# Third layer norm in pairs of tiles, scaled on ScalarE, with router logits behind the first shared group

### Which function is being tuned?

```python
x = x + ffn(layernorm(x))          # the third norm

def ffn(xt):                       # 512 tokens, 8 experts, top 2, 2 shared experts' worth of rows
    scores = softmax(xt @ gate_w.T)
    _, idx = top_k(scores + gate_bias, 2)
    weights = take_along_axis(scores, idx)
    for e in range(8):
        gate_e = sum(where(idx == e, weights, 0))
        y = y + gate_e * ((silu(xt @ w1[e].T) * (xt @ w3[e].T)) @ w2[e].T)
    z = (silu(xt @ sw1.T) * (xt @ sw3.T)) @ sw2.T
    return y + z
```

### What was edited?

The third norm takes its reciprocal roots two tiles at a time, and ScalarE scales each tile, with bias -mean x root. The four transposed tiles go to banks 4 to 7, and both halves of xe are taken from there; xnT is filled from the same banks afterwards, for the logits alone. The logits stand behind the first shared group, the placement counts behind the third instead of the second. Splitting w3a (`high(1,0,0)`, `low(1,0,0)`) stands earlier on both engines, and the first shared product stands before the softmax on VectorE.

```diff
 # GpSimd
-            for t in range(NT):
-                power(2 * NT + 5 + t, t, 1)
+            for p in range(NT // 2):
+                power(2 * NT + 5 + p, 2 * p, 2)
 # TensorE
-            pe.wait_ge(S["x2_done"], NT * H)
             pe.wait_ge(S["pow_wanted"], 2 * NT + 4)
+            for t in range(NT):
+                pe.wait_ge(S["xn_ready"], 2 * NT + t + 1)
+                for c in range(DC):
+                    last = pe.transpose(bank[4 + t][:, c * P:(c + 1) * P], xn[:, t, c * P:(c + 1) * P], ident)
+                last.then_inc(S["xT_done"], 1)
...
-            for t in range(NT):
-                transpose_tile(2, t)
-                if t >= 1:
-                    route_logits(t - 1)
-            route_logits(NT - 1)
...
             pe.wait_ge(S["xr_lo"], NT)
             shared_up(0, 0)
+            for t in range(NT):
+                route_logits(t)
             shared_up(0, 1)
+            shared_up(0, 2)
...
-            shared_up(0, 2)
             shared_up(0, 3)
 # ScalarE
+                    if pair == 1 and l == NLV - 1:
+                        high(1, 0, 0)
...
-            high(1, 0, 0)
...
-            for t in range(NT):
-                act.wait_ge(S["xn_ready"], 2 * NT + t + 1)
-                store_xnT(2, t)
-                act.wait_ge(S["xnT_ready"], 2 * NT + t + 1)
-                act.activation(xe[:, 0, :, t * P:(t + 1) * P], xnT[:, :, t * P:(t + 1) * P],
-                               ACT.Copy).then_inc(S["xr_hi"], 1)
-            act.wait_ge(S["rexp_wanted"], 1)
-            act.activation(rl, rl, ACT.Exp).then_inc(S["rexp_done"], 1)
+            for p in range(NT // 2):
+                act.wait_ge(S["norm_ready"], p + 1)
+                for t in (2 * p, 2 * p + 1):
+                    act.activation(xn[:, t, :], x[:, t, :], ACT.Identity, bias=nb[:, t:t + 1],
+                                   scale=rq[:, t:t + 1]).then_inc(S["xn_ready"], 1)
+                for t in (2 * p, 2 * p + 1):
+                    act.wait_ge(S["xT_done"], 2 * NT + t + 1)
+                    act.activation(xe[:, 0, :, t * P:(t + 1) * P], bank[4 + t][:, :].rearrange("p (c n) -> p c n", c=DC),
+                                   ACT.Copy).then_inc(S["xr_hi"], 1)
+            for t in range(NT):
+                act.wait_ge(S["xr_lo"], t + 1)
+                act.activation(xnT[:, :, t * P:(t + 1) * P], bank[4 + t][:, :].rearrange("p (c n) -> p c n", c=DC),
+                               ACT.Copy).then_inc(S["xnT_ready"], 1)
...
             for n in range(NSH * FC):
                 silu_of(n, 2 * (n % 2))
+                if n == 0:
+                    act.wait_ge(S["rexp_wanted"], 1)
+                    act.activation(rl, rl, ACT.Exp).then_inc(S["rexp_done"], 1)
 # VectorE
             low(0, 0, 0)
+            low(1, 0, 0)
...
+            def split_low(t):
+                dve.wait_ge(S["xr_hi"], t + 1)
+                xl = xe[:, :, :, t * P:(t + 1) * P]
+                dve.tensor_tensor(xl[:, 1], bank[4 + t][:, :].rearrange("p (c n) -> p c n", c=DC), xl[:, 0].bitcast(F32),
+                                  ALU.subtract).then_inc(S["xr_lo"], 1)
+
+            def end_pair(p):
+                ts = slice(2 * p, 2 * p + 2)
+                rsqrt(rq[:, ts], 2 * p, 2)
+                dve.scalar_tensor_tensor(out=nb[:, ts], in0=mv[:, ts, 0], scalar=-1.0, in1=rq[:, ts], op0=ALU.mult,
+                                         op1=ALU.mult).then_inc(S["norm_ready"], 1)
...
                 add_projected(3, t)
                 dve.wait_ge(S["x2_done"], 3 * NT + t + 1)
-                begin_norm(t)
-                if t >= 1:
-                    end_norm(2, t - 1)
-            end_norm(2, NT - 1)
-            low(1, 0, 0)
-            for t in range(NT):
-                ts = slice(t * P, (t + 1) * P)
-                dve.wait_ge(S["xr_hi"], t + 1)
-                dve.tensor_tensor(xe[:, 1, :, ts], xnT[:, :, ts], xe[:, 0, :, ts].bitcast(F32),
-                                  ALU.subtract).then_inc(S["xr_lo"], 1)
+                do(dve.bn_stats(stats[:, t, :], x[:, t, :]))
+                do(dve.bn_aggr(mv[:, t, :], stats[:, t, :]))
+                if t % 2:
+                    dve.tensor_scalar(rs_in[:, t - 1:t + 1], mv[:, t - 1:t + 1, 1], 1e-5, None,
+                                      ALU.add).then_inc(S["pow_wanted"], 1)
+                if t == 2:
+                    end_pair(0)
+            split_low(0)
+            split_low(1)
+            end_pair(1)
+            split_low(2)
+            split_low(3)
...
             after(dve, dve.tensor_tensor(rl, rl, per_tile(mx), ALU.subtract), S["rexp_wanted"])
+            shared_hidden(0)
...
             after(dve, dve.tensor_tensor(sel, hot[0], hot[1], ALU.add), S["sel_ready"])
-            shared_hidden(0)
```

More of the change, by code:

```diff
@@ L243, in perceiver_block @@
                  "hr_done", "hT_hi", "hT_lo", "ye_done", "y_kept", "acc_done", "c0_ready", "identr_ready",
-                 "rs_ready", "pv_done", "o_kept", "ct_lo", "fir_taps", "fir_done", "fir_kept", "stack_ready")
+                 "rs_ready", "norm_ready", "pv_done", "o_kept", "ct_lo", "fir_taps", "fir_done", "fir_kept", "stack_ready")
         S = {n: sem(n) for n in names}
@@ L908, in store_xnT @@
                     act.wait_ge(S["y_done"], NT)
-                if layer == 2:
-                    act.wait_ge(S["qkv_done"], 3 * H)
                 act.activation(xnT[:, :, t * P:(t + 1) * P], bank[t % 2][:, :].rearrange("p (c n) -> p c n", c=DC),
@@ L1460, in _, with product, shared_hidden @@
                 dve.wait_ge(S["x2_done"], 3 * NT + t + 1)
-                begin_norm(t)
-                if t >= 1:
-                    end_norm(2, t - 1)
-            end_norm(2, NT - 1)
-            low(1, 0, 0)
-            for t in range(NT):
-                ts = slice(t * P, (t + 1) * P)
-                dve.wait_ge(S["xr_hi"], t + 1)
-                dve.tensor_tensor(xe[:, 1, :, ts], xnT[:, :, ts], xe[:, 0, :, ts].bitcast(F32),
-                                  ALU.subtract).then_inc(S["xr_lo"], 1)
+                do(dve.bn_stats(stats[:, t, :], x[:, t, :]))
[10 more added lines that the diff above has]
+            split_low(3)
+            def product(dst, n, b):
+                dve.wait_ge(S["fsilu_done"], n + 1)
+                dve.wait_ge(S["h3_done"], n + 1)
+                dve.tensor_tensor(dst, sil, bank[b][:, :], ALU.mult).then_inc(S["prod_ready"], 1)
+            def shared_hidden(n):
+                product(hTe[n // FC][:, n % FC, :], n, 2 * (n % 2) + 1)
             dve.wait_ge(S["rout_done"], NT)
```

### What did one profiled run look like?

The page is one execution under the profiler, slowest core; times in us unless marked ns, Lnnn a source line. Parts: engine busy times, 40 slices in busy tenths (PEclk is TensorE's granted clock), DMA queues, the critical chain, the costliest instruction groups (busy, mean ns, idle before and its releaser), DMA issues.

```text
span 515.2 us, 8206 instructions
## 1 busy us (share of the span) xinstructions
PE 447.8 (87%) x3200; PEld 310.2 (60%) x3200; DVE 325.2 (63%) x597; ACT 168.7 (33%) x209; POOL 68.0 (13%) x71
## 2 busy tenths in 40 slices
PE   1997997999968979899999599999988999999920
PEld 1962333455553566678884588884456888888710
DVE  5442236357964999996658956214139999999604
ACT  1102111227620011122232230121047878888400
POOL 1000000000003760004632100600000000000033
PEclk9999999899968878999969679999999999999985
DMA  8999809432041423028000200860069999999036
GB/s 324 430 426 427 357 0 407 165 97 67 1 164 32 133 50 118 3 69 343 1 1 3 81 0 1 293 239 1 0 254 377 397 382 408 389 408 374 30 97 188
DMA packets 18068, 97.04 MB, mean 188 GB/s; under 512 B 2817, under 2 KB 4481, under 8 KB 10497
## 3 DMA queue, kind: packets, MB, share of 16 engines
q1 hardware_dynamic: 14880, 81.88, 41.3%
q10 hardware_dynamic: 1872, 10.49, 5.8%
q0 software_dynamic: 1280, 4.20, 2.5%
HBM read 86.07 MB, written 13.63 MB: 194 GB/s over the span
## 4 chain that ended last, share of the span: by engine, by line
PE 75%; DVE 17%; issue 3%; DMA 2%; POOL 1%; ACT 1%; POOLq 0%; SPq 0%; ACTq 0%; DVEq 0%
PE bank L788 33%; PE bank L628 8%; PE bank L569 5%; PE bank L596 5%; PE bank L473 3%; PE bank L503 3%; PE bank L524 3%; DVE part L1273 3%; PE bank L483 3%; DVE ring L1273 3%; PE bank L612 1%; PE bank L758 1%; PE bank L776 1%; PE bank L459 1%; DVE x L1439 1%
## 5 line engine op out<-in xcount | busy, mean ns | idle before, releaser
L569 PE MATMUL bank<-xnT,ring 128*128 128x512 f32 x96 | 45.0, 622 | 0.7 <-ACT xnT L911 0.7
L1273 DVE SCALAR_TENSOR_TENSOR part<-ring,cols,part 128x504 f32<-128x504 f32 (+13 forms) x64 | 43.9, 747 | 0.1
L628 PEld LDWEIGHTS bank<-ring 64*64 64x64 f32 x960 | 36.1, 148 | 9.9 <-issue 9.0
L628 PE MATMUL bank<-ring 64*64 64x64 f32 (+1 forms) x960 | 40.4, 241 | 1.7 <-issue 1.6
L1273 DVE SCALAR_TENSOR_TENSOR ring<-bank,cols,ring 128x504 f32<-128x504 f32 (+2 forms) x36 | 26.4, 734 | 16.6 <-ACT ring L957 15.7
L596 PE MATMUL bank<-early,ring 128*32 128x512 f32 (+15 forms) x512 | 34.3, 414 | 0.0
L401 POOL TENSOR_TENSOR small<-small 128x1 f32<-128x1 f32 (+1 forms) x13 | 12.1, 928 | 161.9 <-DVE small L1160 95.4
L569 PEld LDWEIGHTS bank<-xnT,ring 128*128 128x128 f32 x96 | 18.5, 199 | 22.0 <-issue 20.9
L459 PE MATMUL bank<-consts,part 128*128 128x128 f32 x48 | 11.5, 396 | 21.0 <-DVE part L1166 14.1
L1055 ACT ACTIVATE rows<-bank 128x512 f32<-128x512 f32 x20 | 12.0, 598 | 46.1 <-PE bank L788 46.1
L1018 ACT ACTIVATE ring<-bank 128x256 f32<-128x256 f32 x20 | 7.7, 384 | 49.4 <-PE bank L628 48.9
(11 more groups left out here) (216 smaller groups left out, 941.4 us busy)
## 6 DMA issues: line engine op xcount, KB each, us to landing
early<-wffn_in SPq DMA_DIRECT2D x21, 1024.0 KB, 8.4
ring<-ctxT_in SPq DMA_DIRECT2D x4, 2048.0 KB, 27.4
ring<-ctx_in SPq DMA_DIRECT2D x4, 2048.0 KB, 31.8
raw1b<-wffn_in SPq DMA_DIRECT2D x7, 1024.0 KB, 10.6
raw3b<-wffn_in SPq DMA_DIRECT2D x7, 1024.0 KB, 7.5
raw2b<-wffn_in SPq DMA_DIRECT2D x7, 1024.0 KB, 9.0
ring<-firw_in SPq DMA_DIRECT2D x4, 1024.0 KB, 5.8
ring<-wqkv_in SPq DMA_DIRECT2D x1, 3072.0 KB, 12.8
```

What stands on the lines that cost most here:

```text
L569: last = pe.matmul(bank[5 + g % 3][:, :], wqkv[:, j, c, h * P:(h + 1) * P], xnT[:, c, :], start=(c == 0), stop=(c == DC - 1))
L628: last = pe.matmul(dst[s, d], left[s, L * t:L * (t + 1)], right(s, t), start=True, stop=True)
L1273: return dve.scalar_tensor_tensor(out=d, in0=s, scalar=w, in1=d, op0=ALU.mult, op1=ALU.add)
```

### What were the times without the change?

| what | value |
|---|---|
| runs | 518.63, 518.69, 516.26 us |
| median | 518.63 us |
| profiled execution, its own time | 517.0 us |
| its span in the trace | 515.2 us |
| mean granted TensorE clock | 0.927 |
| PE busy | 447.8 us (87%) |
| DVE busy | 325.2 us (63%) |
| ACT busy | 168.7 us (33%) |
| chain that ended last | PE 75%, DVE 17%, issue 3%, DMA 2% |

### What happened to the run time?

Slower: a run takes 0.63% more time than it did.

| | before | changed |
|---|---|---|
| median of 22 runs | 518.72 us | 521.16 us |
| lowest to highest | 514.47 to 524.52 | 516.96 to 523.53 |
| profiled execution, its own time | 517.0 us | 520.28 us |
| its span | 515.2 us | 518.5 us |
| mean granted TensorE clock | 0.927 | 0.928 |

The ratio of the changed kernel to the kernel before is 1.0063, with a 95% interval of 1.0039 to 1.0087: about 3.3 us slower. The two medians are only 2.4 us apart: runs over 1.5% above the fastest of their kernel are left out of the ratio, and these are five of the 22 before (523.29 to 524.52 us) and none of the changed kernel's.

What follows compares the result with a forecast made beforehand. TensorE was taken to bound the kernel around the change, except in one gap. The shorter gap's -3.6 us, logits' +3.7, a further +0.1 and a stall's +0.5 made +0.7 us: 519.2 us, range 516.3 to 522.3.

Steps and rivals of the forecast that it cites:

- The shorter gap: Between the output projections and the shared products on TensorE: less VectorE work lets the shared products begin 3.6 us sooner.
- The scaling on ScalarE: In the gap ahead of the shared products: ScalarE scales a tile of the third norm in 0.6 us.
- The split of w3a: On VectorE: this 2.28 us split leaves the gap ahead of the shared products for an earlier pause.
- The logits row: On TensorE behind 24 shared products: all 32 router-logit matmuls cost about 3.7 us at full clock.
- The rise of the clock: In the first shared group: TensorE's clock rises 3.6 us into the products, as before, now at 299.4 us.
- The step that failed: After the clock's rise: logits priced at full clock, about 3.7 us, ending at 306.7 against 306.5 before; no later fall counted.
- The wait for the fourth group's cover: After the placement counts: one shared group, 5.6 us, covers a 5.2 us slot chain and 0.7 us product; stall about 0.5.
- a late rise as a danger of the clock: At the shared products: a clock staying low until 306 us or beyond costs 2 to 4 us.
- The way to the other side: Ahead of the shared products: scattered transposes hasten the clock's rise to 297, saving one to two us more, giving 517.5 us.

### Why the prediction had the side right and the size too small

The forecast was 519.2 us with a gain of 3.6 us in the gap given back, for +0.7 us in all. The measured median was 521.16 against 518.72, and the ratio 1.0063 (1.0039 to 1.0087), about +3.3 us. The time lies in the range of 516.3 to 522.3, but "slower by over 0.5%", where the ratio lies, had been given 0.23 and "within 0.5%", which its interval still touches, 0.61.

**The main cause.** Before the change, the 32 narrow router-logit matmuls ran on TensorE while VectorE was still splitting operands for the shared groups. They took about 7 us there at the low clock, but without them the shared products could have begun only 2.05 us sooner. The change puts them behind the first shared group, where nothing hides them. In the profiled executions they then take 4.1 us bare, and TensorE's clock falls to 0.5 while they run, which makes the next group 2.7 us longer (8.16 against 5.45 us). That is 6.8 us against 3.2 us won in the gap. With a later wait of 0.8 us and 0.5 us won in two other groups, the stretch up to the fifth shared group is 3.85 us longer. Two runs show the cause. With the logits alone moved in the kernel before, the time was 522.16 us against 518.34, ratio 1.0102 (1.0047 to 1.0156). With three quarters of the logit matmuls left out of the changed kernel, it took 515.23 us against 518.34, ratio 0.9937 (0.9891 to 0.9983): with the row cut, the loss turns into a gain. The profile of that kernel shows the row at 0.8 us and no fall behind it, but not the whole gain, as a late rise and a fall further on cost it about 3 us.

**The shorter gap: right, but credited to the wrong parts.** Forecast 3.6 us, measured 3.24 (15.72 us from the first addition of head 3's projection to the first shared product, against 18.96). The scaling on ScalarE was put at 0.6 us a tile. It took 0.81:

```profile
L1042 ACT ACTIVATE part<-x,small x4: 799/806/812, 284.7 to 290.6; 128x512 f32<-128x512 f32 x4
```

This row of the changed kernel is one line's instructions: count, then shortest, median and longest in ns. The Trainium skill, page "ScalarE: Activation LUTs", section "What ACT_TABLE_LOAD costs", gives 186 ns + 0.833 ns per element, and about 93 ns more for each operand that is a pointer to one value per partition. With two such operands and 512 elements that is an estimate of 798 ns, and the trace agrees. More telling is that with only the logits moved, and every scaling, root and split as before, the shared products started 16.91 us from the same point. So 2.05 of the 3.24 us come from taking the logits out of the gap; pairs, ScalarE and the earlier split of w3a, added to that, bring the other 1.2 us. The forecast named only VectorE's savings as the source of the gain. The split of w3a did fall into a pause, as forecast: from the start of the last attention products (TensorE) to head 0's first addition passed 3.5 us, against 4.0 before.

**The logits row: right in size.** Forecast 3.7 us at full clock, measured 3.5 in two kernels that had it wholly at full clock, and 4.1 where the clock fell inside it. The price came from a row of eight matmuls with one column each (0.79 us), which is luck that held: eight of the logits, with eight columns each, took 0.81.

**The rise of the clock: right here, but not to be relied on.** Forecast 3.6 us into the shared products, as before (3.8 by the granted clock of 0.93 in the microsecond from 303); measured 2.9. In two other kernels with the same work up to there, it came 6.2 us in, and the first group took 8.5 instead of 6.9 us. The Trainium skill, page "TensorE: Matmul & The Clock Gate", section "What's actually happening", says that the window in which activity is watched is free-running and is not reset when the kernel starts, so that the point of the rise varies by 500 ns either way. The traces agree that it varies, but here by more: the same products met the rise 2.9 and 6.2 us in, and the measurement decides.

**The step that failed: "at full clock" for all that follows the rise.** The sum took the second group at 5.4 us, with the clock up for good. In all three traces where the full row began at full clock (the changed kernel, the same with the placement counts put back behind the second shared group, and the kernel before with only the logits moved), the clock fell in the row or about 1 us behind it; the next group took 7.1 to 8.2 us, 1.7 to 2.7 us more. With the logits ahead, at the low clock throughout, there was no fall, but the row took 6.9 us. With a quarter of them there was none in or behind the row either. The prediction counted only a late rise as a danger of the clock, at 2 to 4 us; the danger came from a fall instead.

**The wait for the fourth group's cover: right.** Forecast about 0.5 us (its own terms, 5.2 + 0.7 - 5.6, give 0.3), measured 0.76. With the counts put back behind the second group it was gone.

**The way to the other side did not come.** It had the scattered transposes hasten the clock's rise. Counted from the first addition of head 3's projection, the clock rose 18.6 us in, against 22.7 before. Of these 4.1 us, 3.2 are just the earlier start of the products; the other 0.9 is less than the rise varied between kernels with the same work ahead of it (2.9 and 6.2 us in), and the fall took back more.

**What stays open.** The split between the bare row (3.5 to 4.1 us) and the fall (1.7 to 2.7 us) is read from one profile of each kernel, and how often each fall comes in other executions was not measured. That it varies is likely: over the changed kernel's 22 runs the span goes from 515.1 us at a mean granted clock of 0.934 to 521.7 us at 0.918. That rows of narrow matmuls bring the falls rests on where the falls came, and why one row meets a fall and another does not is not shown. The changed profile also has a fall in the routed part, 1.6 us long in effect, which the profile of before lacks; it is in six of the eight profiles. The kernel with only the logits moved has it, so neither pairs nor ScalarE are needed for it, and the changed kernel with the logits spread and the counts back lacks it, so they do not force it. No run here says what decides it. Nor was the change tried with the logits in TensorE's pauses between the two pairs.

### What carries over to other kernels?

Before a chain ahead of a busy engine is shortened by taking work out of it, ask what that work was hidden under: work that a waiting engine did for nothing is paid in full wherever it is put on that engine later. Price a row of narrow matmuls by two terms, its own length and, in case the clock falls, part of the group behind it at the low clock (1.6 to 2.7 us here). Do not assume that a risen clock stays. And cutting a dense group into short pieces to break up such a row can cost more than the row: with the row spread through the first group the clock stayed low for 16 us.

### What did the runs show of the hardware?

- The granted clock can fall while TensorE shows no idle time. In the changed kernel PE was busy in every microsecond from 295 to 318, and the clock went from 1.0 to 0.5 at 303.8, in a row of matmuls with 8 columns each.
- The same row of narrow matmuls does not always meet a fall. The placement counts, 3.0 to 3.2 us at full clock, met one in four of eight traces (from 0.1 us before to 1.1 us after their end) and not in the others, among them the kernel before and the changed one. The logits row met one in three of the three traces in which it began at full clock.
- Each such fall made the wide products behind it 1.6 to 2.7 us longer.
- Six wide matmuls (2.7 us), eight narrow ones (1.6 us), and so on in turn, ran with the clock at 0.5 for 16 us in both kernels that had this pattern, though TensorE was busy throughout. In the six others, where the first group's 24 wide matmuls stood in one row, the clock rose 2.9 to 6.2 us in.
